# Vision tower on eight cores: step sizes in two channel halves, the last keys ahead of the last values, and bias rows spread over the partitions by PE

## The chip, the cores and the metric

The kernel runs on the 8 cores of one Trainium2 chip (cores 0 to 3 on one die, 4 to 7 on the other). The metric is the time on the device in microseconds, that of the slowest core. In the profile PE is TensorE, DVE is VectorE, ACT is ScalarE, POOL is GpSimd, SP the engine that issues most transfers.

## The reference, cut to what matters

64 images are cut into 64 patches each. Every patch position `n` has its own key, query and value matrices (768 x 192), so 64 x 3 matrices, 113 MB in fp32, are read once. Attention is between the 64 images at one patch position. A layer norm and a projection of the patch follow, then a chain of five linear layers (folded by the kernel into one matrix), a softmax over channels, then a selective scan along the 65 tokens (class token first), then a quantised linear layer.

```python
q = jnp.einsum('bnf,nfd->bnd', flat, Wq) + bq      # k, v alike, with bk and bv
scores = jnp.einsum('bnd,cnd->nbc', q, k) / jnp.sqrt(jnp.float32(ATT))
attn = jnp.einsum('nbc,cnd->bnd', jax.nn.softmax(scores, axis=-1), v)
...
delta = jax.nn.softplus(jnp.einsum('bld,ed->ble', x, Wd) + bd)
Bt = jnp.einsum('bld,nd->bln', x, WB)
Ct = jnp.einsum('bld,nd->bln', x, WC)
A_d = jnp.exp(-delta[..., None] * lam)
B_d = delta[..., None] * Bt[:, :, None, :]
h = a * h + b          # along the tokens
out = jnp.einsum('blk,dk->bld', flat, Wout) + bout
...
out = acc_i32.astype(jnp.float32) * jnp.float32(EFF_SCALE) + bias
```

`delta`, the step sizes, has 192 channels per token; `lam` has 16 states per channel.

## The kernel before

Each core owns 8 of the 64 images and writes their output. Since attention is between all images, each core computes keys and values of all 64 images, and queries of its own 8. So every core reads all the weights: 139 MB.

**The stream.** Patches go in 32 pairs. SP's queue loads into a ring of three pair slots, for each pair, the keys' and queries' weights (`wkq`, two transfers of 1152 KB) and the values' weights (`wv`, two of 576 KB), and for every second pair the patches (768 KB). A slot is loaded anew when PE is done with it (`kq_done`, `v_done`). `load_values(n - 1)` is issued behind the keys of pair n, at the end ahead of them (lines 365 to 414).

**The order.** `schedule()` writes one list, ORDER, and each engine walks through it and does its share of each step. For each pair it has the keys in three parts, the values of the pair before in three parts, and between them the attention steps (`turn`, `score`, `place`, `mix`). PE's value matmuls write one PSUM bank, `ps_v`, which ACT copies out (`copy_v`) before the next pair's values begin.

**The groups.** Sixteen patch tokens of the 8 own images fill 128 rows and make a group; four such groups, and group 0 with the class token. `group_hooks()` lists a group's chain: centre, turn, project, soften, step bias, token turn, step size and split, stack, then seven batches of channel tiles through spread, decay, scan, read and output, then quantise, the last linear layer and the store. The hooks of groups 0 to 3 are dealt out between the steps of later pairs; those of the last group stand at the end, behind the last pair.

**Step sizes.** PE multiplies the turned tokens `xsT` by Wd into `ps_w[1]` (two halves of 96 channels side by side), and by WB and WC into `ps_w[2]` (`step_size`). ACT makes softplus of it in three functions and copies B and C to `bc_rep` (`split`, lines 788 to 793). VectorE forms `delta` and splits it into three bf16 parts (lines 975 to 984), ACT copies the pieces of the first two parts into `d_stack`, VectorE those of the third (lines 803, 990). `spread_steps` multiplies `d_stack` by a 0/1 matrix, so that each step size stands on the 16 rows of its states: 24 tiles of 8 channels in seven batches of 2, 4, 4, 4, 4, 4 and 2. Tiles 12 to 23 are the second channel half. The three PSUM banks `ps_w` take the batches in turn. Per batch VectorE makes the scan's input (line 1010), ACT the decay factors (line 813), VectorE the scan (line 1018) and the product with C (line 1026), PE the output.

**Bias rows.** `bout` and `bffn` are broadcast from DRAM over 128 partitions at the start, 96 KB each, on ACT's queue with six other small transfers; all eight share the semaphore `small_loaded`, for which PE's fold of the linear layers waits. The values' bias `bv` is loaded once for each group into `bv_ring`, 128 rows of 768 B (96 KB), on SP's queue.

## Time and profile before

| | |
|---|---|
| three runs | 472.4, 473.12, 472.91 us; median 472.91 |
| the profiled execution | 476.41 us; span of its slowest core, 0: 474.9 us |
| spans of cores 0 to 7 | 474.9, 474.4, 470.9, 471.8, 469.9, 470.6, 473.1, 472.0 us |
| busy on core 0 | PE 392.0 us (83%), DVE 135.2 (28%), ACT 106.8 (22%), POOL 25.4 (5%) |
| DMA on core 0 | 139.22 MB in 23862 packets, mean 293 GB/s |
| granted clock of PE | 0.924 of full speed over the span of core 0 |

The span is from the first to the last instruction of a core; the execution's time is 1.5 us more. A row of the timeline has the start, the duration, the instruction and, in brackets, how long its engine had stood idle and what released it; a group of like instructions stands in one row, with its count behind the x. The trace counts each fp32 matmul as two.

### The profile page before, as it was taken

The numbers are of one execution on the slowest core, as the hardware profiler recorded it, in microseconds if no ns is written. First come the engines' busy times: TensorE is split into PE (matmuls) and PEld (weight loads), VectorE is DVE, ScalarE is ACT, GpSimd is POOL, SyncE is SP. The second block draws the span as 40 slices with busy tenths as digits, with TensorE's granted clock in tenths as the row PEclk, the third lists the DMA queues.
The fourth block names the chain that finished last, engine by engine and source line by source line (L and its number), as shares of the span: only waits on it lengthen the run. The fifth ranks groups of instructions, "written<-read, shape, count | busy, mean of one in ns | idle before, by whom it ended". The sixth has DMA issues, their size and how long they took to land.

```text
span 474.9 us, 10965 instructions; the slowest of 8 cores (469.9 to 474.9 us)
## 1 busy us (share of the span) xinstructions
PE 392.0 (83%) x4520; PEld 292.8 (62%) x4520; DVE 135.2 (28%) x384; ACT 106.8 (22%) x356; POOL 25.4 (5%) x94
## 2 busy tenths in 40 slices
PE   0979999698986879998668989997589899987494
PEld 0979977466654557776435767765357577755372
DVE  4000011013220237520001457300013492101394
ACT  1021111014201144121001353111013431111450
POOL 0000000010000100010010100100101001100000
PEclk9989999899997998999778899999789899999558
DMA  7999999999999999999999999999999999980000
GB/s 196 271 326 329 321 336 330 325 332 332 332 330 330 337 326 338 329 332 334 333 325 332 338 328 340 330 332 331 327 332 331 345 335 333 329 285 25 1 1 8
DMA packets 23862, 139.22 MB, mean 293 GB/s; under 512 B 2867, under 2 KB 4166, under 8 KB 15238
## 3 DMA queue, kind: packets, MB, share of 16 engines
q1 hardware_dynamic: 22576, 137.44, 87.7%
q10 hardware_dynamic: 1238, 1.09, 1.0%
q8 instruction: 37, 0.61, 0.5%
q14 instruction: 11, 0.09, 0.1%
HBM read 138.12 MB, written 0.40 MB: 292 GB/s over the span
## 4 chain that ended last, share of the span: by engine, by line
DMA 39%; PE 38%; SPq 7%; DVE 7%; issue 3%; ACT 3%; POOL 2%; ACTq 1%; POOLq 0%; DVEq 0%
DMA ring<-in_wkq 33%; PE ps_w L419 13%; PE ps_kq L419 9%; PE ps_o L419 7%; DMA bffn_bc<-in_bffn 5%; PE ps_v L419 5%; SPq L401 3%; SPq L413 2%; DVE work L1018 2%; ACT d_stack L803 2%; PE ps_mix L419 2%; SPq L372 2%; PE ps_att L419 1%; DVE work L1026 1%; PE ps_att L533 1%
## 5 line engine op out<-in xcount | busy, mean ns | idle before, releaser
L419 PE MATMUL ps_kq<-ring,xring 128*8 128x96 f32 (+1 forms) x2304 | 124.3, 298 | 35.5 <-DMA ring<-in_wkq 35.2
L419 PEld LDWEIGHTS ps_kq<-ring,xring 128*8 128x8 f32 (+1 forms) x2304 | 93.4, 114 | 54.7 <-issue 47.8
L419 PE MATMUL ps_v<-ring,xring 128*64 128x192 f32 x768 | 85.1, 343 | 2.0 <-DMA ring<-in_wv 1.3
L419 PEld LDWEIGHTS ps_v<-ring,xring 128*64 128x64 f32 x768 | 47.5, 138 | 25.8 <-issue 18.8
L922 DVE TENSOR_TENSOR kT_sb<-ps_att,p 96x256 f32<-96x256 f32 x32 | 13.4, 420 | 165.7 <-PE ps_att L533 165.7
L419 PE MATMUL ps_o<-wout,work 128*128 128x192 f32 (+1 forms) x240 | 44.1, 348 | 1.9 <-DVE work L1026 1.7
L813 ACT ACTIVATE work<-ps_w,neglam 128x128 f32<-128x128 f32 (+1 forms) x120 | 32.4, 347 | 35.3 <-DVE work L1010 35.3
L419 PEld LDWEIGHTS ps_o<-wout,work 128*128 128x128 f32 (+1 forms) x240 | 34.0, 179 | 5.8 <-DVE work L1026 4.3
L1018 DVE TENSOR_TENSOR_SCAN work<-work 128x544 f32<-128x544 f32 (+3 forms) x35 | 33.3, 952 | 0.0
L754 ACT ACTIVATE prob<-ps_att,smax 40x64 f32<-40x64 f32 x32 | 9.9, 308 | 84.6 <-DVE smax L933 84.6
L765 ACT ACTIVATE probT<-ps_att 128x16 f32<-128x16 f32 x32 | 5.9, 183 | 100.6 <-PE ps_att L419 100.6
L1010 DVE TENSOR_TENSOR work<-ps_w,bc_rep 128x512 f32<-128x512 f32 (+3 forms) x35 | 18.0, 515 | 23.0 <-PE ps_w L419 23.0
L419 PE MATMUL ps_w<-ring 128*128 128x192 f32 x72 | 14.4, 371 | 12.1 <-DMA ring<-in_w3t 12.1
L743 ACT ACTIVATE kq_sb<-ps_kq 128x288 f32<-128x288 f32 x32 | 13.1, 411 | 40.2 <-PE ps_kq L419 40.2
L419 PEld LDWEIGHTS ps_w<-ring 128*128 128x128 f32 x72 | 14.2, 223 | 12.1 <-issue 12.1
L419 PE MATMUL ps_w<-d_stack,stack_spread 96*128 96x128 bf16 (+1 forms) x120 | 13.0, 232 | 10.3 <-ACT d_stack L803 9.9
L419 PE MATMUL ps_mix<-v_sb,probT 128*32 128x193 f32 x64 | 17.3, 354 | 1.7 <-ACT v_sb L749 1.3
L419 PEld LDWEIGHTS ps_w<-d_stack,stack_spread 96*128 96x128 bf16 x120 | 8.3, 108 | 16.6 <-issue 15.9
L1026 DVE TENSOR_TENSOR work<-work,bc_rep 128x512 f32<-128x512 f32 (+3 forms) x35 | 18.3, 523 | 0.3
L1124 POOL COPY xown<-xring 128x96 f32<-128x96 f32 x32 | 7.6, 269 | 197.6 <-DMA xring<-in_x 132.1
L533 PE MATMUL ps_att<-ident,kq_sb 128*96 128x128 f32 x96 | 17.1, 286 | 0.5 <-ACT kq_sb L743 0.5
L419 PE MATMUL ps_att<-kT_sb,qT_sb 96*8 96x64 f32 x256 | 13.0, 220 | 2.3 <-issue 1.6
(144 smaller groups left out, 324.0 us busy)
## 6 DMA issues: line engine op xcount, KB each, us to landing
ring<-in_wkq SPq DMA_DIRECT2D x64, 1152.0 KB, 27.3
ring<-in_wv SPq DMA_DIRECT2D x64, 576.0 KB, 27.1
xring<-in_x SPq DMA_DIRECT2D x16, 768.0 KB, 28.0
ring<-in_w3t SPq DMA_DIRECT2D x3, 768.0 KB, 12.6
work<-in_w2t SPq DMA_DIRECT2D x1, 2304.0 KB, 23.7
wout<-in_w1t SPq DMA_DIRECT2D x1, 2304.0 KB, 30.2
wout<-in_wout SPq DMA_DIRECT2D x1, 2304.0 KB, 24.8
ring<-in_w SPq DMA_DIRECT2D x1, 576.0 KB, 6.4
```

The costliest lines, as they stand in the source:

```text
L372: sp.dma_start(ring[:, at + i * PIECE // 2:at + (i + 1) * PIECE // 2], a["wv"][n, i]).then_inc(v_loaded[n % RING][i], 16)
L401: sp.dma_start(ring[:, at:at + PIECE], a["wkq"][n, i]).then_inc(kq_loaded[n % RING][i], 16)
L413: sp.dma_start(bv_ring[0:g.M, g.g % 2, :], a["bv"][OWN * (g.t0 - 1):OWN * (g.t0 - 1) + g.M, :]).then_inc(bv_loaded[g.g % 2], 16)
L419: return nc.tensor.matmul(o, l, r, start=start, stop=stop, skip_group_check=True)
L533: last = nc.tensor.transpose(ps_att[0:DH, i * 128:(i + 1) * 128], kq_sb[:, i * DH:(i + 1) * DH], ident[:, :])
L743: fn(kq_sb[:, :], ps_kq[:, 0:D + DH], ACT.Copy).wait_op(kq_done, n + 1, "sem-ge").then_inc(kq_copied, 1)
L754: fn(prob[:, :], ps_att[0:SR, SCORE], ACT.Exp, scale=ATT_SCALE, bias=smax[:, 1:2]).wait_op(score_bias, n + 1, "sem-ge").then_inc(weighed, 1)
L813: last = fn(segments(a_buf, g, j, j + 1)[:, :, 1:], ps_w[i % 3][:, (j - j0) * g.M:(j - j0 + 1) * g.M].rearrange("p (b t) -> p b t", t=g.T) ...
L922: v.tensor_tensor(kT_sb[:, :, :, :].rearrange("p h e c -> p (h e) c"), ps_att[0:DH, 0:256].rearrange("p (i c) -> p i c", c=NB), bk[:, n, : ...
L1010: v.tensor_tensor(in_tiles(segments(db_buf, g, j0, j1)[:, :, 1:]), rep, b, ALU.mult).wait_op(rep_ps, g.b0 + i + 1, "sem-ge").then_inc(inpu ...
L1018: v.tensor_tensor_scan(h_buf[:, j0 * w:j1 * w], a_buf[:, j0 * w:j1 * w], db_buf[:, j0 * w:j1 * w], 0.0, ALU.mult, ALU.add).wait_op(decay_r ...
L1026: v.tensor_tensor(y_buf[:, j0 * g.M:j1 * g.M].rearrange("p (j b t) -> p j b t", t=g.T, b=OWN), in_tiles(segments(h_buf, g, j0, j1)[:, :, 1 ...
```

## The change

**Step sizes.** The work on step sizes is done by channel halves. The two halves have PSUM banks of their own (`STEP_BANKS`, `BC_BANKS`; the second half takes `ps_o`), PE makes the first half of Wd's product and B, then the second half and C, and signals after each. ACT's softplus of the first half, its parts on VectorE and its pieces in `d_stack` come at the old place; the softplus of the second half follows the first batch's decays, its split and stack stand with the second batch (`SECOND_HALF`). The parts and the low pieces of the second half are made by POOL (`split_second_half`). PE waits for the pieces that a tile needs, not for the whole stack.

**Last pair.** `schedule()` puts the keys of pair 31 ahead of the values of pair 30, and SP issues them in that order.

**Bias rows.** `bout` and `bffn` come as one row each, `bv` once for all groups as 64 rows. PE multiplies a row by ones, or a group's 16 rows by a 0/1 matrix, into the free half of `ps_v`, and ACT copies the result to `bout_bc`, `bffn_bc` or `bv_bc`. `attnT` now shares its memory with `xsT`.

In the diff the lines taken out of `step_size`, `spread_steps`, `split` and `stack` are left out; they stand in the kernel above.

```diff
+SECOND_HALF = (0, 1, 1)
...
-    hooks += [["token_turn"], ["step_size", "split"]] + 0 * wait + [["stack"]]
+    hooks += [["token_turn"], ["step_size", "softplus", "split"]] + 0 * wait + [["stack"]]
+    second = {at: [] for at in SECOND_HALF}
+    for at, step in zip(SECOND_HALF, ("softplus", "split", "stack")):
+        second[at].append((step, 1))
     for i in range(g.nb + SCAN_LAG + OUTPUT_LAG):
         step = [("spread", i), ("scan", i - SCAN_LAG), ("decay", i), ("read", i - SCAN_LAG),
                 ("output", i - SCAN_LAG - OUTPUT_LAG)]
         hooks.append([(name, j) for name, j in step if 0 <= j < g.nb])
+        hooks[-1] += second.get(i, [])
         hooks += 0 * wait if g is not GROUPS[-1] else []
     hooks += [["quantise"]] + 2 * wait + [["quant_turn"], ["ffn", "finish"], ["store"]]
...
     last = ends[final]
-    for part in range(3):
-        order.append(("v", part, final - 1))
-        if part == 1:
-            order.append(("place", 0, final - 1))
-            order.append(("mix", 0, final - 2))
-        hook()
-    order.append(("copy_v", 0, final - 1))
     order.append(("kq", 0, final))
     hook()
-    order.append(("mix", 0, final - 1))
+    order.append(("place", 0, final - 1))
     order.append(("kq", 1, final))
     order.append(("copy_kq", 0, final))
+    order.append(("mix", 0, final - 2))
+    hook()
+    order.append(("v", 0, final - 1))
+    order.append(("turn", 0, final))
+    hook()
+    order.append(("v", 1, final - 1))
+    order.append(("score", 0, final))
+    hook()
+    order.append(("v", 2, final - 1))
+    order.append(("copy_v", 0, final - 1))
+    order.append(("place", 0, final))
     order.append(("v", 0, final))
-    order.append(("turn", 0, final))
+    order.append(("mix", 0, final - 1))
     order.append(("v", 1, final))
-    order.append(("score", 0, final))
     order.append(("v", 2, final))
     order.append(("copy_v", 0, final))
-    order.append(("place", 0, final))
     order.append(("mix", 0, final))
...
         small = [
-            (p128[:, :], a["p128"]), (p96[:, :], a["p96"]), (rows1[:, :], a["rows1"]), (rows2[:, :], a["rows2"]),
+            (p128[:, :], a["p128"]), (p96[:, :], a["p96"]), (rows1, a["rows1"]), (rows2, a["rows2"]),
             (w8i[:, :, :], a["w8"]), (e_sb[0:OWN, :], a["cls"].partition_broadcast(OWN)),
-            (bout_bc[:, :], a["bout"].partition_broadcast(128)), (bffn_bc[:, :], a["bffn"].partition_broadcast(128))]
+            (bout_row, a["bout"].partition_broadcast(1)), (bffn_row, a["bffn"].partition_broadcast(1))]
...
                 if n < NPAIR:
                     if n == RING - 1:
...
+                if n not in (0, RING):
                     load_values(n - 1)
                 if n == RING - 1:
                     sp.wait_ge(fold_ps, 3 * KT)
                     sp.dma_start(wout[:, :, :], a["wout"]).then_inc(wout_loaded, 16)
                     sp.wait_ge(weff_ps, 1)
                     load_values(n)
-                if n < NPAIR and n == GROUP_OF[n].p0:
-                    g = GROUP_OF[n]
-                    if g.g > 2:
-                        sp.wait_ge(attn_ready, g.g - 2)
-                    sp.dma_start(bv_ring[0:g.M, g.g % 2, :],
-                                 a["bv"][OWN * (g.t0 - 1):OWN * (g.t0 - 1) + g.M, :]).then_inc(bv_loaded[g.g % 2], 16)
+                if n == 1:
+                    sp.dma_start(bv_rows, a["bv"].rearrange("(g t b) d -> t g b d", g=len(GROUP_PAIRS), b=OWN)[:, :, 0, :]).then_inc(
+                        bv_loaded, 16)
...
+            def spread_row(index, source, row):
+                pe.wait_ge(rows_copied, index)
+                mm(ps_v[:, D:2 * D], source, row, True, True)
             def values(n, part):
                 if part == 0 and n:
                     pe.wait_ge(v_copied, n)
+                if part == 0 and n < 2:
+                    spread_row(n, ones1, (bout_row, bffn_row)[n])
+                elif part == 0 and n == GROUP_OF[n].last - 3:
+                    if n == 4:
+                        pe.wait_ge(by_token_ready, 1)
+                        pe.wait_ge(bv_loaded, 16)
+                    spread_row(GROUP_OF[n].g + 1, by_token, bv_rows[:, GROUP_OF[n].g - 1, :])
...
             def step_halves(g):
-                return [ps_w[1][0:DH, h * g.M:(h + 1) * g.M] for h in range(2)]
+                return [bank[0:DH, 0:g.M] for bank in STEP_BANKS]
...
             def step_size(g):
                         last = mm(halves[h], wd[:, k, h * DH:(h + 1) * DH], tokens[k], False, k == 1)
                         if h == k == 0:
                             last.wait_op(xsT_ready, g.g + 1, "sem-ge")
+                    last.then_inc(wd_ps, 1)
                     for k in range(2):
+                        last = mm(BC_BANKS[h][:, 0:g.M], wbc[:, k, h, :, :].rearrange("p c n -> p (c n)"), tokens[k],
                                   k == 0, k == 1)
+                    last.then_inc(bc_ps, 1)
...
             def spread_steps(g, i):
                 if g.g == 0:
                     pe.wait_ge(spread_ready, 3)
+                if 1 <= i <= 2:
+                    pe.wait_ge(bc_ready, 2 * g.g + i)
                 if i >= 3:
                     pe.wait_ge(decay_ready, g.b0 + i - 2)
                 j0, j1 = g.batches[i]
                 for j in range(j0, j1):
                     h, jj = divmod(j, NT // 2)
                     third, q = divmod(jj, QUAD // CT)
+                    if q == 0 or j == j0:
+                        pe.wait_ge(high_stacked[h], 6 * g.g + (3, 4, 6)[third])
+                        pe.wait_ge(low_stacked[h], 3 * g.g + third + 1)
                     cols = slice((j - j0) * g.M, (j - j0 + 1) * g.M)
                     at = (third * 2 + h) * g.M
+                    last = mm(REP_BANKS[i % 3][:, cols], stack_spread[:, q, :], d_stack[:, at:at + g.M], True, True)
                 last.then_inc(rep_ps, 1)
...
+                if n < 2:
+                    fn((bout_bc, bffn_bc)[n][:, :], ps_v[:, D:2 * D], ACT.Copy).wait_op(v_done, n + 1, "sem-ge").then_inc(rows_copied, 1)
+                elif n == g.last - 3:
+                    act.wait_ge(attn_ready, g.g - 1)
+                    fn(bv_bc[:, :], ps_v[:, D:2 * D], ACT.Copy).wait_op(v_done, n + 1, "sem-ge").then_inc(rows_copied, 1)
                 fn(v_sb[:, n - g.p0, 0:D], ps_v[:, 0:D], ACT.Copy).wait_op(v_done, n + 1, "sem-ge").then_inc(v_copied, 1)
...
+            def soft_plus(g, h):
+                c, cols = 2 * g.g + h + 1, slice(h * g.M, (h + 1) * g.M)
                 if g.g:
+                    act.wait_ge(delta_ready, 2 * g.g)
+                fn(dexp[:, cols], STEP_BANKS[h][0:DH, 0:g.M], ACT.Abs).wait_op(wd_ps, c, "sem-ge").then_inc(abs_ready, 1)
+                fn(dexp[:, cols], dexp[:, cols], ACT.Exp, scale=-1.0).wait_op(abs_ready, c, "sem-ge").then_inc(dexp_ready, 1)
+                fn(dexp[:, cols], dexp[:, cols], ACT.Ln, bias=1.0).wait_op(dexp_ready, c, "sem-ge").then_inc(dln_ready, 1)
+                if g.g and h == 0:
                     act.wait_ge(y_ready, g.b0)
+                fn(bc_rep[:, cols], BC_BANKS[h][:, 0:g.M], ACT.Copy).wait_op(bc_ps, c, "sem-ge").then_inc(bc_ready, 1)
+            def stack(g, h):
+                if g.g and h == 0:
                     act.wait_ge(rep_ps, g.b0)
+                for part, third in ((0, 0), (0, 1), (1, 0), (1, 1), (0, 2), (1, 2)):
+                    if third == 0:
+                        act.wait_ge((part0_ready, part1_ready)[part][h], g.g + 1)
+                    at = (third * 2 + h) * g.M
+                    fn(d_stack[QUAD * part:QUAD * (part + 1), at:at + g.M],
+                       d_part[QUAD * third:QUAD * (third + 1), part, h * g.M:(h + 1) * g.M], ACT.Copy).then_inc(high_stacked[h], 1)
...
+            def split(g, h):
+                c, cols = 2 * g.g + h + 1, slice(h * g.M, (h + 1) * g.M)
+                if g.g and h == 0:
                     dve.wait_ge(rep_ps, g.b0)
+                v.scalar_tensor_tensor(delta[:, cols], STEP_BANKS[h][0:DH, 0:g.M], 0.0, dexp[:, cols], ALU.max,
+                                       ALU.add).wait_op(dln_ready, c, "sem-ge").then_inc(delta_ready, 1)
+                if h == 1:
+                    return
+                v.tensor_copy(d_part[:, 0, cols], delta[:, cols]).wait_op(delta_ready, c, "sem-ge").then_inc(part0_ready[0], 1)
                 v.tensor_tensor(delta[:, cols], delta[:, cols], d_part[:, 0, cols],
+                                ALU.subtract).wait_op(part0_ready[0], g.g + 1, "sem-ge").then_inc(rest_ready[0], 1)
+                v.tensor_copy(d_part[:, 1, cols], delta[:, cols]).wait_op(rest_ready[0], g.g + 1, "sem-ge").then_inc(part1_ready[0], 1)
                 v.tensor_tensor(d_part[:, 2, cols], delta[:, cols], d_part[:, 1, cols],
+                                ALU.subtract).wait_op(part1_ready[0], g.g + 1, "sem-ge").then_inc(parts_ready[0], 1)
+                dve.wait_ge(parts_ready[0], g.g + 1)
                 for third in range(3):
+                    at = third * 2 * g.M
+                    v.tensor_copy(d_stack[2 * QUAD:3 * QUAD, at:at + g.M],
+                                  d_part[QUAD * third:QUAD * (third + 1), 2, cols]).then_inc(low_stacked[0], 1)
...
+            def split_second_half(g):
+                cols = slice(g.M, 2 * g.M)
+                if g.g:
+                    pool.wait_ge(high_stacked[1], 6 * g.g)
+                p.tensor_copy(d_part[:, 0, cols], delta[:, cols]).wait_op(delta_ready, 2 * g.g + 2, "sem-ge").then_inc(part0_ready[1], 1)
+                p.tensor_tensor(delta[:, cols], delta[:, cols], d_part[:, 0, cols],
+                                ALU.subtract).wait_op(part0_ready[1], g.g + 1, "sem-ge").then_inc(rest_ready[1], 1)
+                p.tensor_copy(d_part[:, 1, cols], delta[:, cols]).wait_op(rest_ready[1], g.g + 1, "sem-ge").then_inc(part1_ready[1], 1)
+                p.tensor_tensor(d_part[:, 2, cols], delta[:, cols], d_part[:, 1, cols],
+                                ALU.subtract).wait_op(part1_ready[1], g.g + 1, "sem-ge").then_inc(parts_ready[1], 1)
+                pool.wait_ge(parts_ready[1], g.g + 1)
+                if g.g:
+                    pool.wait_ge(rep_ps, g.b0)
+                for third in range(3):
+                    at = (third * 2 + 1) * g.M
+                    p.tensor_copy(d_stack[2 * QUAD:3 * QUAD, at:at + g.M],
+                                  d_part[QUAD * third:QUAD * (third + 1), 2, cols]).then_inc(low_stacked[1], 1)
+                    pool.wait_ge(low_stacked[1], 3 * g.g + third + 1)
```

SP's queue at its end, before (`ring<-in_wkq` are keys' and queries' weights, `ring<-in_wv` values'):

```order
L390 DMA xring<-in_x 128x1536
L401 DMA ring<-in_wkq 128x2304 x2
L372 DMA ring<-in_wv 128x1152 x4
L401 DMA ring<-in_wkq 128x2304 x2
L372 DMA ring<-in_wv 128x1152 x2
```

and with the change:

```order
L405 DMA xring<-in_x 128x1536
L414 DMA ring<-in_wkq 128x2304 x2
L387 DMA ring<-in_wv 128x1152 x2
L414 DMA ring<-in_wkq 128x2304 x2
L387 DMA ring<-in_wv 128x1152 x4
```

The last two transfers of keys have moved ahead of two transfers of values.

PE at the last pair, before, from the first half of its keys on (`ps_kq` are keys and queries, `ps_v` values, `ps_att` scores, `ps_mix` the weighted values):

```order
L419 MATMUL ps_kq<-ring,xring 64x192 x6
L419 MATMUL ps_kq<-ring,xring 8x96 x12
L419 MATMUL ps_mix<-v_sb,probT 32x193
L419 MATMUL ps_kq<-ring,xring 64x192 x6
L419 MATMUL ps_kq<-ring,xring 8x96 x12
L419 MATMUL ps_v<-ring,xring 64x192 x6
L533 MATMUL ps_att<-ident,kq_sb 96x128 x3
L419 MATMUL ps_v<-ring,xring 64x192 x2
L419 MATMUL ps_att<-kT_sb,qT_sb 8x64 x4
L419 MATMUL ps_v<-ring,xring 64x192 x4
L419 MATMUL ps_att<-pick,prob 64x16 x2
L419 MATMUL ps_mix<-v_sb,probT 32x193
L587 MATMUL ps_w<-ident,attn 96x128 x2
```

and with the change:

```order
L429 MATMUL ps_kq<-ring,xring 64x192 x6
L429 MATMUL ps_kq<-ring,xring 8x96 x12
L429 MATMUL ps_att<-pick,prob 64x16 x2
L429 MATMUL ps_kq<-ring,xring 64x192 x6
L429 MATMUL ps_kq<-ring,xring 8x96 x12
L429 MATMUL ps_mix<-v_sb,probT 32x193
L429 MATMUL ps_v<-ring,xring 64x192 x4
L555 MATMUL ps_att<-ident,kq_sb 96x128 x3
L429 MATMUL ps_v<-ring,xring 64x192 x4
L429 MATMUL ps_att<-kT_sb,qT_sb 8x64 x4
L429 MATMUL ps_v<-ring,xring 64x192 x4
L429 MATMUL ps_att<-pick,prob 64x16 x2
L429 MATMUL ps_v<-ring,xring 64x192 x6
L429 MATMUL ps_mix<-v_sb,probT 32x193
L429 MATMUL ps_v<-ring,xring 64x192 x6
L429 MATMUL ps_mix<-v_sb,probT 32x193
```

The 12 value matmuls of pair 30 and a mix have moved behind the last keys, between the steps of pair 31's scores.

ACT in the last group, before, from its functions of the step sizes to its last decay (line 813 is the decay):

```order
L788 ACTIVATE dexp<-ps_w 96x256
L789 ACTIVATE dexp<-dexp 96x256
L790 ACTIVATE dexp<-dexp 96x256
L793 ACTIVATE bc_rep<-ps_w 128x256
L803 ACTIVATE d_stack<-d_part 32x256 x6
L813 ACTIVATE work<-ps_w,neglam 128x8x16 x24
```

and with the change (lines 818 to 820 are the functions, 842 the decay):

```order
L818 ACTIVATE dexp<-ps_w 96x128
L819 ACTIVATE dexp<-dexp 96x128
L820 ACTIVATE dexp<-dexp 96x128
L823 ACTIVATE bc_rep<-ps_w 128x128
L833 ACTIVATE d_stack<-d_part 32x128 x6
L842 ACTIVATE work<-ps_w,neglam 128x8x16 x2
L818 ACTIVATE dexp<-ps_o 96x128
L819 ACTIVATE dexp<-dexp 96x128
L820 ACTIVATE dexp<-dexp 96x128
L823 ACTIVATE bc_rep<-ps_w 128x128
L842 ACTIVATE work<-ps_w,neglam 128x8x16 x4
L833 ACTIVATE d_stack<-d_part 32x128 x6
L842 ACTIVATE work<-ps_w,neglam 128x8x16 x18
```

Each instruction has half the columns, and the second half stands behind the first batch's decays.

## Rows read from the trace of the kernel before

**Rows 1.** The view of the cores: span and granted clock of the slowest core.

```profile
core 0: 474.9 us, clock 0.924
```

**Rows 2.** Windows: us, busy us by engine (count), clock, DMA share, GB/s.

```profile
30.00:420.00 390.00, 341.19 (x4167) 251.85 (x4165) 105.01 (x308) 87.97 (x298) 21.75 (x76) 0.94 1.00 331
424.00:428.00 4.00, 2.41 (x24) 1.47 (x26) 0.00 (x0) 0.51 (x2) 0.00 (x0) 1.00 0.49 200
```

**Rows 3.** ACT's DMA queue, 0 to 30 us: packets, MB, engines' time.

```profile
q10 hardware_dynamic: 678, 0.69, 10.9%
```

**Rows 4.** Windows, from 14 to 18 us, columns as in rows 2.

```profile
14.00:18.00 4.00, 4.00 (x17) 4.00 (x16) 0.00 (x0) 0.00 (x0) 0.00 (x0) 1.00 0.95 179
```

**Rows 5.** Timeline of PE in the fold: start, us, instruction [idle before].

```profile
29.36 0.82 PE L419 MATMUL ps_o<-ring,p 128*1 128x192 f32 x12 [2.79 <-DMA bffn_bc<-in_bffn]
```

**Rows 6.** SP's last issues, lines 401 and 372: duration ns, start, us to landing.

```profile
L401 SPq DMA_DIRECT2D ring<-in_wkq x1: 602/602/602, 406.8 to 406.8; - x1
...
DMA to landing us min/median/max: 23.4/23.4/23.4
...
L372 SPq DMA_DIRECT2D ring<-in_wv x1: 328/328/328, 411.9 to 411.9; - x1
...
DMA to landing us min/median/max: 19.7/19.7/19.7
...
L372 SPq DMA_DIRECT2D ring<-in_wv x1: 794/794/794, 412.3 to 412.3; - x1
...
DMA to landing us min/median/max: 20.7/20.7/20.7
```

**Rows 7.** Timeline of PE, from 422 to 437 us.

```profile
422.49 1.20 PE L419 MATMUL ps_v<-ring,xring 128*64 128x192 f32 x12 [0.63 <-ACT v_sb L749]
...
430.38 1.81 PE L419 MATMUL ps_kq<-ring,xring 128*64 128x192 f32 x36 [0.64 <-DMA ring<-in_wkq]
...
434.71 0.87 PE L419 MATMUL ps_v<-ring,xring 128*64 128x192 f32 x8
...
436.29 0.49 PE L419 MATMUL ps_mix<-v_sb,probT 128*32 128x193 f32 x2 [0.37 <-ACT probT L765]
```

**Rows 8.** Timeline of all engines, from 443 to 457 us.

```profile
443.68 2.15 PE L419 MATMUL ps_w<-xsT,p 96*96 96x128 f32 x8 [0.47 <-ACT xsT L780]
...
445.65 2.04 PE L419 MATMUL ps_w<-xsT,wbc 96*128 96x128 f32 x8
...
447.18 0.42 DVE L975 SCALAR_TENSOR_TENSOR delta<-ps_w,dexp 96x256 f32<-96x256 f32 x1 [4.16 <-ACT dexp L790]
...
448.15 2.56 ACT L803 ACTIVATE d_stack<-d_part 32x256 bf16<-32x256 bf16 x6
...
450.86 1.23 PE L419 MATMUL ps_w<-d_stack,stack_spread 96*128 96x128 bf16 x10 [3.16 <-ACT d_stack L803]
...
452.38 0.72 DVE L1018 TENSOR_TENSOR_SCAN work<-work 128x272 f32<-128x272 f32 x1
...
453.72 1.14 ACT L813 ACTIVATE work<-ps_w,neglam 128x128 f32<-128x128 f32 x4 [0.16 <-DVE work L1010]
453.94 1.28 DVE L1018 TENSOR_TENSOR_SCAN work<-work 128x544 f32<-128x544 f32 x1
...
455.14 0.66 DVE L1010 TENSOR_TENSOR work<-ps_w,bc_rep 128x512 f32<-128x512 f32 x1
...
456.32 1.28 DVE L1018 TENSOR_TENSOR_SCAN work<-work 128x544 f32<-128x544 f32 x1
```

**Rows 9.** POOL's instructions by line and form: count, busy us, mean ns, idle before.

```profile
L1124 POOL COPY xown<-xring 128x96 f32<-128x96 f32 x32 | 7.6, 269 | 197.6 <-DMA xring<-in_x 132.1 <-PE ps_w L419 65.5
```

**Rows 10.** Timeline of core 1, POOL and VectorE, at 264 us.

```profile
264.45 0.63 POOL L1124 COPY xown<-xring 128x96 f32<-128x96 f32 x2 [0.44 <-DMA xring<-in_x]
...
264.54 0.42 DVE L969 SCALAR_TENSOR_TENSOR resid<-e_sb,z_stat,bout_bc 128x192 f32<-128x192 f32 x1
```

137 lines of the change are left out of this document (55 added, 82 removed).

## The prediction

> **What bounds the kernel now.** I read the view of the cores first, then the windows, then the landings of the last pair, then the timeline behind the last transfer. The slowest core sets the time: core 0 with 474.9 us [rows 1]. From 30 to 420 us its 16 DMA engines are busy all the time at 331 GB/s while PE works 341 of 390 us, so the stream of weights is the bound; after 424 us it runs out [rows 2]. What follows is a serial tail of some 44 us in which hardly a byte moves: the last keys land at 406.8 + 23.4 = 430.2 us, the last values at 411.9 + 19.7 = 431.6 and 412.3 + 20.7 = 433.0 us [rows 6], then PE finishes pair 31 [rows 7], then the last group of 16 tokens runs its step sizes, scan and feed-forward alone [rows 8]. So the time is the end of the stream, plus PE's work behind it, plus the chain of one group. The same work of groups 1 to 3 lies beside the stream and costs nothing while PE keeps some slack.
>
> All positions are on core 0 of the profiled execution, 476.41 us. It lies 3.5 us above the median of the three runs, 472.91; the difference that I work out is taken from the median.
>
> **1. Bias rows.** Removed: two broadcasts of 96 KB on ACT's queue at the start, and four loads of 96 KB on SP's. Added: one load of 48 KB and two rows of 768 B. That is 589,824 - 50,688 = 539,136 B less. At the stream's 331 GB/s [rows 2] it is worth 1.6 us, the lower end. All these are packets of 768 B, and small ones cost more: in the first 30 us ACT's queue took 10.9% of the engines' time for 0.69 MB [rows 3], so 3.27 us / 0.69 MB = 4.7 us per MB against 3.0 for the stream; at that price 0.54 MB is worth 2.6 us. The upper end: between 14 and 18 us, with the broadcasts under way, the engines are busy for 0.95 of the time but move 179 GB/s [rows 4]; against 331 that is 0.61 MB or 1.8 us lost, and if the broadcasts are the whole reason, it comes back too: 4.4 us. I take **2.5 us**, next to ACT's queue's own price, since the kind of packet is the same. SP's four issues go too, but SP is not late: a transfer lands 20 to 23 us after its issue [rows 6], all of it queue. PE's wait of 2.79 us for a broadcast before the bias rows of the fold [rows 5] ends sooner; that is worth nothing, since the DMA engines are busy without a gap from 30 us on, whatever PE does then. In the place of the loads PE gets six matmuls of 128x192 and ACT six copies. PE's idle 49 of 390 us [rows 2] covers them; without that cover they would cost 6 x 0.49 = 2.9 us (a mix is as large [rows 7]).
>
> The Trainium skill (HBM Reference, section Specifications (TRN2)) gives a core about 358 GB/s when both cores of a domain stream, so that bytes, not packets, count; by it this term would be an estimated 1.5 us and the sum 471.0.
>
> **2. Last keys ahead of values.** SP now issues the keys of pair 31 before the values of pair 30. Two halves of values land 1.4 us apart at the end of the stream (431.6, 433.0) [rows 6], so the last keys come 2 x 1.4 = 2.8 us sooner, at 427.4. But the values of pair 30, which PE had worked off before the last keys came, now stand behind them in PE's queue. Before, from the start at the last keys to the end of the last mix: 430.38 to 436.78, 6.4 us [rows 7]. Added: the values of pair 30, 24 matmuls as the trace counts them (each fp32 product twice), three steps of 8; such a step shows as 0.87 us with its pipelined end [rows 7], I take 0.8, so 2.4 us; the wait for the copy of the values, 0.63 us [rows 7], since one bank holds them; a mix, 0.35 without its pipelined end. That is 3.4 us, of which 0.4 fills the wait of 0.37 that stood before the last mix [rows 7]. So 3.0 us more work behind keys that come 2.8 us sooner: **a loss of 0.2 us**. Ends: if PE were never late, the tail would hang on the last values at 433.0: the 12 matmuls that need them (1.20 us [rows 7]), a copy of 0.4 and a mix of 0.49 give 435.1 instead of 436.8, a gain of 1.7; if PE waits once more for a copy, about 0.4, a loss of 0.6.
>
> **3. Step sizes in two halves.** Before: PE works from 443.68 to 447.69 on both projections, ScalarE's three functions end in a delta at 447.18, VectorE splits it in three parts, ACT copies six pieces (2.56 us), and the first spread starts at 450.86 [rows 8]. Now the first half's step sizes are done after a quarter of PE's 4 us, at 444.7. With half the columns I take 0.29 us for an ACT instruction (a decay of 128 columns: 1.14 / 4 [rows 8]) and 0.31 for a stack copy instead of 0.43: functions until 445.7, delta, parts and low stack on VectorE until 447.4, the first three stack copies until 447.4. PE ends its projections at 447.7, so the first spread starts there, **3.1 us sooner**.
>
> Not all of it stays. ACT's queue then holds the first two decays (0.6), the three functions of the second half (0.9) and its copy, ahead of the next decays; VectorE has the second delta ahead of the first scan. That delta can start only at 450.2, the scan follows at 450.5 instead of 452.38 [rows 8]: **1.9 us** left. Then the second half's parts and its low stack are seven dependent instructions on POOL. A copy of 96 columns takes 0.27 us there [rows 9], so I take 0.35 each at 128 and 0.07 between; the fifth, the first that PE needs, would end at 452.6, in time for the fourth batch, which is the first to need the second half. With ACT's six second-half copies ahead of its third decays, 1.5 us would be left.
>
> But POOL would not run free. On core 1 POOL's two copies (each 0.27, so 0.54 as a pair) took 0.63 us when VectorE held an instruction with two SBUF inputs, resid, from 264.54 to 264.96 [rows 9, 10]: the second ended only after VectorE's. Of VectorE's instructions here, the scan (1.28 us) and the read of states have two SBUF inputs; the input product reads PSUM. So I let POOL's first instruction wait for the first scan, the third for the first read, the fourth for the second scan: its first stack copy ends at 454.2, PE spreads until 454.5, the fourth input starts at 454.6 instead of 455.14 and the third scan at 455.8 instead of 456.32 [rows 8]. **0.5 us** is left, with 0.1 for the shorter steps around it **0.6 us**. Ends: 1.9 gained, 0.3 lost (if POOL's instructions take 0.5 us each and lose every time). What is late next is VectorE, which from the second full scan on runs 2.38 us per batch without a break (453.94 to 456.32 [rows 8]) and is untouched.
>
> The Trainium skill (SBUF — State Buffer, section SBUF: two separate sides) says that VectorE and GpSimd share a pair of ports as an exclusive lock, held for a whole instruction, when VectorE has two SBUF inputs. The trace agrees as far as 0.63 us for two copies instead of 0.54 goes; without the lock this term would be the 1.5 us and the sum 469.1.
>
> **Sum.** -2.5 + 0.2 - 0.6 = -2.9 us: 476.41 becomes 473.5, and the median 472.91 becomes **470.0 us**.
>
> **Rivals.**
> A, all three parts pay: POOL finds its gaps (1.5) and the order is worth its 1.7: -2.5 - 1.7 - 1.5 = -5.7, 467.2 us. For it: between scans the input product (0.66 us [rows 8]) reads PSUM and leaves POOL a gap in every batch. Against it: PE's added 3.4 us, all of it in rows.
> B, the bias rows were hidden: the stream's end hangs on its slowest engine, not on the bytes. Then 0 + 0.2 - 0.6 = -0.4, 472.5 us, no change. For it: the stream fades (0.49 busy from 424 to 428 us [rows 2]) instead of stopping; against it: every engine carried its share of the small packets.
> C, slower: in groups 1 to 3 PE's queue stands at the fourth batch's spread, waiting for POOL's chain, with keys and values of the stream behind it. With each of five instructions behind a scan that is 5 x (1.28 + 0.35) = 8 us. PE's slack decides: from 424 to 428 us it is idle 1.6 of 4 us [rows 2] and before the last keys 0.64 [rows 7], 2.2 in all. A stall in the third group above 2.2 us moves the end by the rest; above 5.1 us the kernel is slower than before. At 8 us: -2.9 + 5.8 = +2.9, 475.8 us. Against it: VectorE has gaps between batches there, and the first half comes sooner.
>
> **How the numbers follow.** The forecast has 0.6, A 0.2, B 0.12, C 0.08. What a measurement of this kernel can tell from no change is about 0.2%, 0.95 us. Of the forecast's own span (2.5 may be 1.6 to 4.4, the order 1.7 gained to 0.6 lost, the halves 1.9 gained to 0.3 lost) some 0.04 lies above 471.96. Faster: 0.56 + 0.2 + 0.04 from B and C together = 0.80; same: 0.03 + 0.08 + 0.03 = 0.14; slower: 0.01 + 0.05 = 0.06. The range takes in A with 0.8 us more of the first term, 466.4, and B, 472.5; outside lie C and the far ends.
>
> **What would show it.** Right: 0.54 MB less in the totals and the last values landing about 2.5 us sooner; PE without a wait for a transfer between the last keys and the last mix, some 9 us; the first spread about 4.1 us after the first step-size matmul instead of 7.2 (443.68 to 450.86 [rows 8]); POOL's second-half instructions longer than 0.35 us beside scans; VectorE idle before its fourth input. Wrong: if the stream ends at the same moment, step 1 fails; if PE waits for the last values, step 2; if POOL's seven take 3 us in all, step 3's lock. The forecast as a whole is wrong if the time is above 472.5 or below 466.4.

## The result, and the profile after

The change takes 470.01 us (median of 20 runs, 468.75 to 474.98) where the kernel before takes 473.94 (20 runs, 472.37 to 477.11): ratio 0.9927, 95% interval 0.9909 to 0.9945, so 3.5 us faster (2.6 to 4.3). The ratio is worked out from the single runs; the two medians alone would give 0.9917. The forecast was 2.9 us faster. The execution that was profiled is a slower one, 473.03 us, whose cores 4 to 7 had a granted clock of 0.84 to 0.86 over the whole span, so what follows reads core 0 where it names no mean, and slow runs are left out of every ratio below.

The view of the cores, to be set beside [rows 1]:

```profile
core 0: 464.5 us, clock 0.918
...
core 5: 471.5 us, clock 0.847
```

The page of the change: packets and bytes of the whole span, and ACT's queue. Before it was 23862 packets and 139.22 MB.

```profile
DMA packets 23084, 138.70 MB, mean 294 GB/s; under 512 B 2789, under 2 KB 3386, under 8 KB 14458
...
q10 hardware_dynamic: 954, 0.89, 0.7%
```

778 packets and 0.52 MB are gone; the diff takes out 0.54. Windows of core 0, columns as in [rows 2, 4]:

```profile
14.00:18.00 4.00, 4.00 (x26) 4.00 (x25) 0.76 (x3) 0.00 (x0) 0.00 (x0) 1.00 1.04 336
30.00:420.00 390.00, 350.27 (x4269) 257.15 (x4267) 104.25 (x312) 95.98 (x347) 31.80 (x104) 0.93 0.99 332
```

Between 14 and 18 us the engines move 336 GB/s where they moved 179 [rows 4]; in the long stretch 332 where it was 331. On the mean of the eight cores it is 342 GB/s from 12 to 24 us, where it was 288. What the stream gains lies mostly in the first microseconds. The last issues of keys (line 414) and values (line 387), beside [rows 6]:

```profile
L414 SPq DMA_DIRECT2D ring<-in_wkq x1: 668/668/668, 391.3 to 391.3; - x1
...
DMA to landing us min/median/max: 25.0/25.0/25.0
...
L387 SPq DMA_DIRECT2D ring<-in_wv x1: 668/668/668, 402.4 to 402.4; - x1
...
DMA to landing us min/median/max: 20.6/20.6/20.6
```

The last keys land at 391.3 + 25.0 = 416.3 us, before it was 430.2; the last values at 402.4 + 20.6 = 423.0, before 433.0. Averaged over the eight cores (and over cores 0 to 3 alone) the last values land at 423.9 us, before, over all eight, at 430.2: 6.3 us sooner, where the forecast had 2.5. One profile of a run that was 2.5 us above its kernel's median overstates it; the experiments settle it below. PE behind the last keys, beside [rows 7]:

```profile
416.50 1.81 PE L429 MATMUL ps_kq<-ring,xring 128*64 128x192 f32 x36 [0.89 <-DMA ring<-in_wkq]
...
418.92 0.87 PE L429 MATMUL ps_v<-ring,xring 128*64 128x192 f32 x8 [0.29 <-DMA ring<-in_wv]
...
421.31 0.87 PE L429 MATMUL ps_v<-ring,xring 128*64 128x192 f32 x8
...
422.81 1.20 PE L429 MATMUL ps_v<-ring,xring 128*64 128x192 f32 x12 [0.30 <-ACT v_sb L779]
...
424.38 1.20 PE L429 MATMUL ps_v<-ring,xring 128*64 128x192 f32 x12
426.01 0.51 PE L429 MATMUL ps_mix<-v_sb,probT 128*32 128x193 f32 x2 [0.43 <-ACT v_sb L779]
```

The order is the one forecast. From its start on the last keys to the end of the last mix PE takes 426.52 - 416.50 = 10.0 us; 9.4 was forecast. It waits for a transfer once, 0.29 us, for the copy of the values twice, 0.30 and 0.43. The tail, beside [rows 8]:

```profile
433.49 1.23 PE L429 MATMUL ps_w<-xsT,p 96*96 96x128 f32 x4 [0.47 <-ACT xsT L810]
...
437.63 0.95 PE L429 MATMUL ps_w<-d_stack,stack_spread 96*128 96x128 bf16 x6
...
440.20 0.71 DVE L1049 TENSOR_TENSOR_SCAN work<-work 128x272 f32<-128x272 f32 x1
440.34 0.65 POOL L1163 CAST d_part<-delta 96x128 bf16<-96x128 f32 x1 [8.45 <-DVE delta L1011]
...
441.56 0.29 POOL L1166 CAST d_part<-delta 96x128 bf16<-96x128 f32 x1
...
442.05 1.52 DVE L1049 TENSOR_TENSOR_SCAN work<-work 128x544 f32<-128x544 f32 x1
442.61 1.87 POOL L1174 COPY d_stack<-d_part 32x128 bf16<-32x128 bf16 x3 [0.19 <-POOL d_part L1167]
...
443.80 0.37 PE L429 MATMUL ps_w<-d_stack,stack_spread 96*128 96x128 bf16 x2 [2.35 <-POOL d_stack L1174]
...
444.14 0.98 PE L429 MATMUL ps_o<-resid,by_row 128*128 128x192 f32 x2
...
445.41 1.28 DVE L1049 TENSOR_TENSOR_SCAN work<-work 128x544 f32<-128x544 f32 x1
```

The first spread starts 4.14 us after the first step-size matmul, where it was 7.18: 3.0 us sooner (forecast 3.1). The first scan starts 6.71 after it instead of 8.70: 2.0 sooner (1.9). POOL's first cast takes 0.65 us beside VectorE's first scan, its second cast of the same size 0.29; the low stack of three copies takes 1.87, of which the first, beside the second scan, takes 1.04 and the other two 0.29 each; PE waits 2.35 us for it. The third scan starts 11.92 after the first step-size matmul instead of 12.64: 0.7 sooner (0.5). Up to here the times came as forecast. Then the residual's product (444.14) and the outputs still stand behind that wait in PE's queue, and this is where the forecast stops being right.

### The profile page after: what moved, and what is told of

It is laid out like the page before. It is cut to its first block, busy times and chain, and to the rows that moved or that the text cites. A ratio compares the mean times of both kernels' runs of the same rounds, so it can differ in the third digit from the quotient of the medians.

```text
span 471.5 us, 11269 instructions; the slowest of 8 cores (464.5 to 471.5 us)
## 1 busy us (share of the span) xinstructions
PE 417.4 (89%) x4532; PEld 308.0 (65%) x4532; DVE 135.0 (29%) x391; ACT 115.6 (25%) x412; POOL 38.5 (8%) x129
## 4 chain that ended last, share of the span: by engine, by line
PE 64%; DMA 25%; DVE 3%; ACT 2%; issue 2%; POOL 2%; SPq 1%; POOLq 0%; ACTq 0%
DMA ring<-in_wkq 23%; PE ps_kq L429 17%; PE ps_w L429 17%; PE ps_v L429 11%; PE ps_o L429 11%; PE ps_mix L429 3%; PE ps_att L429 3%; DMA ring<-in_w3t 2%; PE ps_att L555 2%; ACT d_stack L833 1%; PE ps_w L609 1%; POOL d_part L1163 1%; SPq L414 1%; DVE work L1049 1%; DVE work L1059 0%
## 5 line engine op out<-in xcount | busy, mean ns | idle before, releaser
L429 PE MATMUL ps_kq<-ring,xring 128*8 128x96 f32 (+1 forms) x2304 | 130.0, 306 | 17.5 <-DMA ring<-in_wkq 17.0
L429 PEld LDWEIGHTS ps_kq<-ring,xring 128*8 128x8 f32 (+1 forms) x2304 | 96.2, 117 | 38.0 <-issue 27.7
L429 PE MATMUL ps_v<-ring,xring 128*64 128x192 f32 x768 | 93.8, 371 | 0.4 <-ACT v_sb L779 0.4
L429 PEld LDWEIGHTS ps_v<-ring,xring 128*64 128x64 f32 x768 | 51.0, 148 | 26.7 <-issue 17.6
L429 PE MATMUL ps_o<-wout,work 128*128 128x192 f32 (+1 forms) x240 | 48.4, 371 | 0.1
L429 PEld LDWEIGHTS ps_o<-wout,work 128*128 128x128 f32 (+1 forms) x240 | 38.1, 196 | 2.8 <-issue 1.3
L1041 DVE TENSOR_TENSOR work<-ps_w,bc_rep 128x512 f32<-128x512 f32 (+3 forms) x35 | 18.2, 520 | 23.2 <-PE ps_w L429 23.1
L768 ACT ACTIVATE kq_sb<-ps_kq 128x288 f32<-128x288 f32 x32 | 13.2, 412 | 38.8 <-PE ps_kq L429 38.8
L555 PE MATMUL ps_att<-ident,kq_sb 128*96 128x128 f32 x96 | 18.5, 306 | 3.0 <-ACT kq_sb L768 3.0
L555 PEld LDWEIGHTS ps_att<-ident,kq_sb 128*96 128x96 f32 x96 | 9.6, 131 | 13.3 <-issue 8.0
L833 ACT ACTIVATE d_stack<-d_part 32x128 bf16<-32x128 bf16 (+1 forms) x60 | 17.2, 287 | 2.3 <-POOL d_part L1166 0.8
## 6 DMA issues: line engine op xcount, KB each, us to landing
work<-in_w2t SPq DMA_DIRECT2D x1, 2304.0 KB, 20.6
```

Source lines behind the costliest of these rows:

```text
L429: return nc.tensor.matmul(o, l, r, start=start, stop=stop, skip_group_check=True)
L555: last = nc.tensor.transpose(ps_att[0:DH, i * 128:(i + 1) * 128], kq_sb[:, i * DH:(i + 1) * DH], ident[:, :])
L768: fn(kq_sb[:, :], ps_kq[:, 0:D + DH], ACT.Copy).wait_op(kq_done, n + 1, "sem-ge").then_inc(kq_copied, 1)
L833: fn(d_stack[QUAD * part:QUAD * (part + 1), at:at + g.M], d_part[QUAD * third:QUAD * (third + 1), part, h * g.M:(h + 1) * g.M], ACT.Copy). ...
L1041: v.tensor_tensor(in_tiles(segments(db_buf, g, j0, j1)[:, :, 1:]), rep, b, ALU.mult).wait_op(rep_ps, g.b0 + i + 1, "sem-ge").then_inc(inpu ...
```

## The experiments

Times are medians in device microseconds; each ratio is to the kernel before, run in the same set, on the same chip. It took 474.28 us in set A, 471.82 in B and 471.70 in C, so runs are compared within their set. Every kernel that has only a part of the change also has its supporting edits (one tile for the small rows, `attnT` in the memory of `xsT`, new constants); order alone has them too, and is not told from the kernel before. "The tail" is the time from the second instruction of the last mix (0.18 us after its row's start) to the end of a core's span.

| set | kernel | median us | ratio to before | 95% interval | tails of the 8 cores |
|---|---|---|---|---|---|
| A | bias rows alone | 468.67 | 0.9884 | 0.9861 to 0.9907 | 38.3 to 38.8 |
| A | order alone | 473.87 | 0.9989 | 0.9968 to 1.0010 | 38.4 to 38.8 |
| A | halves alone | 474.07 | 0.9996 | 0.9973 to 1.0018 | 37.9 to 39.1 |
| A | change with the old order | 469.46 | 0.9905 | 0.9878 to 0.9931 | 38.2 to 39.2 |
| B | the change | 467.33 | 0.9921 | 0.9898 to 0.9944 | 38.2 to 39.4 |
| B | change with whole step sizes | 467.81 | 0.9919 | 0.9889 to 0.9948 | 38.3 to 38.7 |
| B | single rows at the start alone | 468.88 | 0.9942 | 0.9920 to 0.9963 | 38.2 to 38.7 |
| B | one load of bv alone | 470.17 | 0.9975 | 0.9953 to 0.9997 | 38.2 to 38.9 |
| C | the change | 468.27 | 0.9935 | 0.9910 to 0.9959 | 38.3 to 39.5 |
| C | bias rows alone | 466.97 | 0.9902 | 0.9874 to 0.9931 | 38.4 to 38.9 |
| C | residual ahead of the fourth spread | 466.31 | 0.9892 | 0.9863 to 0.9921 | 37.9 to 38.8 |
| C | without POOL's chain | 466.28 | 0.9888 | 0.9862 to 0.9914 | 36.9 to 37.8 |

### The three parts one by one

Theory P is the prediction's sum. Rival R was formed from the two profiles: the bias rows are worth far more, and the other two parts give some of it back.

**Bias rows alone**: the kernel before with the hunks on `small`, `spread_row`, `copy_v` and the one load of `bv`.

```diff
-            (bout_bc[:, :], a["bout"].partition_broadcast(128)), (bffn_bc[:, :], a["bffn"].partition_broadcast(128))]
+            (bout_row, a["bout"].partition_broadcast(1)), (bffn_row, a["bffn"].partition_broadcast(1))]
...
+                if n == 1:
+                    sp.dma_start(bv_rows, a["bv"].rearrange("(g t b) d -> t g b d", g=len(GROUP_PAIRS), b=OWN)[:, :, 0, :]).then_inc(
+                        bv_loaded, 16)
```

> Only the bias rows are changed; order of the last pair and step sizes as before. Theory P (the prediction's terms): 2.5 us faster than before, ratio 0.995; the last values land 2.5 us sooner than before, averaged over the cores. Rival R (read from the two profiles: stream's end 6.3 us sooner on the mean of the cores): the bias rows alone are worth 5 to 6 us, ratio 0.988 to 0.990, 3 to 4 us of it before 60 us and about 0.9 us at each of the later loads of 96 KB.

Measured 0.9884, 5.5 us faster (4.4 to 6.6): R's price holds, P's falls. Averaged over the cores, the last values land at 423.9 us. In the three profiles of kernels with the old bias rows (before, order alone, halves alone) that is 430.2, 427.0 and 428.6, mean 428.6: the stream ends 4.7 us sooner.

**Order alone**: the kernel before with the new end of `schedule()`.

```diff
-                if n == NPAIR - 1:
-                    load_values(n - 1)
...
-                if n not in (0, RING, NPAIR - 1):
+                if n not in (0, RING):
                     load_values(n - 1)
```

> Only the order of the last pair is changed. Theory P: 0.2 us slower, ratio 1.000; last mix ends 9.4 us after PE starts on the last keys. Rival R: what the bias rows give beyond 3.5 us is taken back here, 1.5 to 2.5 us slower, ratio 1.003 to 1.005, with PE's 10 us behind the last keys and a fallen clock on some cores while PE waits for them. Rival A of the prediction: 1.7 us faster, ratio 0.996.

Measured 0.9989 (0.9968 to 1.0010): no difference, as P had it; R and A are not borne out, though A's 0.996 lies only just outside. From the landing of the last keys to the last mix it is 9.4 to 9.7 us on six cores, 10.1 and 11.3 on the other two; with the old order 6.2 (bias rows alone, seven of eight cores).

**Halves alone**: the kernel before with `soft_plus`, `split`, `stack` by halves, `split_second_half` and the hooks.

```diff
-    hooks += [["token_turn"], ["step_size", "split"]] + 0 * wait + [["stack"]]
+    hooks += [["token_turn"], ["step_size", "softplus", "split"]] + 0 * wait + [["stack"]]
...
+        hooks[-1] += second.get(i, [])
```

> Only the step sizes are made in two halves. Theory P: 0.6 us faster, ratio 0.9987, from the first step-size matmul to the last instruction 0.6 us less than before (31.2 us on core 0 of before). Rival A: 1.5 us faster, 0.997. Rival C: PE's queue stands behind POOL's chain in groups 1 to 3 and the kernel is slower, ratio above 1.002.

Measured 0.9996 (0.9973 to 1.0018), which does not tell 0.6 us from nothing. The tails tell more: three cores have 37.9 to 38.1 us, five have 38.6 to 39.1, mean 38.51, where the kernel before has 38.4 to 39.1, mean 38.65. Rival C is not there: its ratio above 1.002 lies outside the interval, and the last values land at 428.6 us on the mean of the cores, before at 430.2.

**The change with the old order**: the diff with the old end of `schedule()` and of SP's queue put back.

```diff
+                if n == NPAIR - 1:
+                    load_values(n - 1)
...
-                if n not in (0, RING):
+                if n not in (0, RING, NPAIR - 1):
```

> The change with the last pair in the old order: bias rows and halves. Theory P: 3.1 us faster than before, ratio 0.9935, 0.2 us better than the whole change. Rival R: 5 to 6 us faster, ratio 0.988 to 0.989, clearly better than the whole change (0.9927).

Measured 0.9905. That is 1.0 us below the first result of the whole change (0.9927), but the intervals overlap (0.9878 to 0.9931 and 0.9909 to 0.9945): what the order costs inside the change stays open. P's 0.9935 lies just outside the interval, R's 0.988 to 0.989 inside.

### Where the bias rows' gain is made

**The change once more**, with no edit.

> The whole change once more, to be set beside the parts on one chip. If the parts add (bias rows alone 0.9884, order alone 0.9989, halves alone 0.9996), it should come out at 0.987 on these runs; if order and halves take part of the gain back once the stream ends sooner, at 0.991 to 0.994 as in its first 20 runs.

Measured 0.9921, in the second range. In this set the bias rows' two halves come to 0.9917 (below), so its times alone don't show that something is taken back. The tails do: 38.2 to 39.4 us, where the three other kernels of the set stay under 39.0.

**The change with whole step sizes**: the diff without the hunks on halves.

```diff
-                return [bank[0:DH, 0:g.M] for bank in STEP_BANKS]
+                return [ps_w[1][0:DH, h * g.M:(h + 1) * g.M] for h in range(2)]
```

> The change with whole step sizes: bias rows and order. Theory P: 0.6 us slower than the whole change. Theory H (halves gain nothing, since PE at the lower clock is late for the fifth batch): equal to or up to 0.5 us faster than the whole change, tail from the last mix to the end 38.4 to 38.8 us on every core, where the halves have either 38.2 or 39.1.

Measured 0.9919 against 0.9921: the halves gain nothing here. The tails are as theory H has them, 38.3 to 38.7 us on every core, against 38.2 on three cores and 39.2 to 39.4 on five for the whole change in the same set.

**Single rows at the start alone**: the kernel before with `bout` and `bffn` as rows, and the four loads of `bv` kept.

```diff
-            (bout_bc[:, :], a["bout"].partition_broadcast(128)), (bffn_bc[:, :], a["bffn"].partition_broadcast(128))]
+            (bout_row, a["bout"].partition_broadcast(1)), (bffn_row, a["bffn"].partition_broadcast(1))]
```

> Only the two broadcasts at the start become single rows; the four loads of 96 KB stay, order and step sizes as before. If the gain of 5.5 us is made at the start: 3.5 to 4 us faster than before, ratio 0.992, no stretch between 14 and 22 us with less than 300 GB/s on the mean of the cores. Theory P (by ACT's queue's price): 0.9 us, ratio 0.998.

Measured 0.9942: 2.7 us faster (1.7 to 3.8), three times P's 0.9 and less than the 3.5 to 4 of the other expectation. Window of core 0, columns as in [rows 2]:

```profile
14.00:18.00 4.00, 4.00 (x17) 4.00 (x17) 0.76 (x3) 0.00 (x0) 0.00 (x0) 1.00 1.05 352
```

352 GB/s, where the kernel before has 179 [rows 4]. On the mean of the eight cores it is 351 against 252, and 343 against 288 from 12 to 24 us.

**One load of bv alone**: the kernel before with `bv` loaded once, and the two broadcasts kept.

```diff
-                    sp.dma_start(bv_ring[0:g.M, g.g % 2, :],
-                                 a["bv"][OWN * (g.t0 - 1):OWN * (g.t0 - 1) + g.M, :]).then_inc(bv_loaded[g.g % 2], 16)
+                    sp.dma_start(bv_rows, a["bv"].rearrange("(g t b) d -> t g b d", g=len(GROUP_PAIRS), b=OWN)[:, :, 0, :]).then_inc(
+                        bv_loaded, 16)
```

> Only the four loads of 96 KB become one of 48 KB; the two broadcasts at the start stay, order and step sizes as before. If each load of 96 KB costs 0.5 us of the stream: 1.6 us faster, ratio 0.9966. If it costs only its bytes: 1.0 us, ratio 0.998. If they cost nothing and all lies at the start: ratio 1.000.

Measured 0.9975: 1.2 us faster (0.1 to 2.2), between the price by bytes (1.0) and the price by ACT's queue (1.6). With the broadcasts kept the dip stays, on core 0:

```profile
14.00:18.00 4.00, 4.00 (x21) 4.00 (x21) 0.00 (x0) 0.00 (x0) 0.00 (x0) 1.00 0.95 246
```

On the mean of the cores it is 287 GB/s from 12 to 24 us. So the broadcasts make the dip, and most of their price is the dip: 2.7 us for 0.2 MB, whose bytes are worth 0.6. The loads of `bv` have packets of the same size and cost some 0.3 us each, so the size of the packets alone is not the price; what in a broadcast slows the stream was not tested.

### What takes the halves' gain back

**The change as base of set C**, with no edit.

> The whole change, as the base of the other three runs on this chip: ratio 0.992 as in both earlier calls. From the last mix to the end of the span each core takes either 38.2 us (where the lower clock lasts 17.1 us) or 39.1 (where it lasts 20.5 us).

Measured 0.9935. The batches are counted from one here, seven in all; the input that the expectations call the fifth is that of the sixth batch. Two cores of this run show the split. Core 2, timeline from the last mix on; its tail is 39.5 us:

```profile
424.64 0.14 PEld L429 LDWEIGHTS ps_mix<-v_sb,probT 128*32 128x32 f32 x2 [0.78 <-ACT v_sb L779]
...
442.42 0.37 PE L429 MATMUL ps_w<-d_stack,stack_spread 96*128 96x128 bf16 x2 [2.35 <-POOL d_stack L1174]
...
442.76 0.98 PE L429 MATMUL ps_o<-resid,by_row 128*128 128x192 f32 x2
...
444.04 1.28 DVE L1049 TENSOR_TENSOR_SCAN work<-work 128x544 f32<-128x544 f32 x1
...
445.24 2.87 PE L429 MATMUL ps_o<-wout,work 128*128 128x192 f32 x8
...
447.90 0.63 PE L429 MATMUL ps_w<-d_stack,stack_spread 96*128 96x128 bf16 x4
...
448.58 0.69 DVE L1041 TENSOR_TENSOR work<-ps_w,bc_rep 128x512 f32<-128x512 f32 x1 [0.60 <-PE ps_w L429]
```

and its window at the lower clock, columns as in [rows 2]:

```profile
428.00:448.00 20.00, 12.25 (x52) 9.81 (x52) 13.07 (x27) 11.71 (x41) 4.58 (x11) 0.50 0.00 0
```

Core 6, with a tail of 38.3 us:

```profile
444.56 1.28 DVE L1049 TENSOR_TENSOR_SCAN work<-work 128x544 f32<-128x544 f32 x1
...
445.75 1.74 PE L429 MATMUL ps_o<-wout,work 128*128 128x192 f32 x8
...
447.32 0.39 PE L429 MATMUL ps_w<-d_stack,stack_spread 96*128 96x128 bf16 x4
...
448.40 0.67 DVE L1041 TENSOR_TENSOR work<-ps_w,bc_rep 128x512 f32<-128x512 f32 x1
```

and its windows:

```profile
428.00:446.00 18.00, 10.24 (x47) 7.82 (x48) 11.03 (x26) 10.57 (x37) 4.59 (x11) 0.53 0.00 1
446.00:448.00 2.00, 2.00 (x15) 1.94 (x15) 2.00 (x3) 1.14 (x4) 0.00 (x0) 0.95 0.00 0
```

On both cores POOL lets PE go at the same point, the third scan starts 19.2 us after the last mix, and PE starts the eight matmuls of the second output batch 1.2 us later. On core 2 the clock is still 0.5 of full speed (1.2 GHz), they take 2.87 us, the spread of the sixth batch behind them starts at 447.90, and VectorE stands 0.60 us before the input of that batch (448.58). On core 6 the clock has come back to full speed (0.95 in the window from 446), they take 1.74, and VectorE does not wait. The lower clock lasted 20.5 us on core 2 and 17.1 us on core 6. The input of the sixth batch starts 23.8 us after the last mix on core 2 and 23.1 on core 6; that is 0.7 of the 1.2 us between their tails, the rest comes in the last 8 us.

In the kernel before the lower clock lasted 20.5 us on every core too, without such a wait: there PE started the eight matmuls 0.13 us behind the third scan (456.32 [rows 8]), not 1.2.

```profile
456.45 2.93 PE L419 MATMUL ps_o<-wout,work 128*128 128x192 f32 x8 [0.31 <-DVE work L1026]
```

**Bias rows alone**, once more, as in set A.

> Bias rows alone, once more, now on the same chip as the whole change. If order and halves take back gain: 0.988, clearly faster than the whole change. If its first result (0.9884) was partly the chip: 0.9917, the sum of its two halves (0.9942 and 0.9975), no different from the whole change. Last mix to end 38.3 to 38.8 us on every core.

Measured 0.9902, 4.6 us faster (3.3 to 5.9), between the two expectations, and 1.3 us below the whole change beside it; the intervals overlap, so the times do not decide. Its tails are 38.4 to 38.9 us, mean 38.53, those of the whole change 38.3 to 39.5, mean 38.98.

**Residual ahead of the fourth spread**: one matmul of PE moved from the head of the first output batch to the place where PE waits for POOL.

```diff
+                if i == 3 and not g.narrow:
+                    pe.wait_ge(delta_ready, 2 * g.g + 2)
+                    pe.wait_ge(by_row_ready, 1)
+                    pe.wait_ge(resid_ready, g.g + 1)
+                    mm(ps_o[0:g.M, 0:D], by_row[:, :], resid[0:g.M, :], True, False)
                 if i >= 3:
                     pe.wait_ge(decay_ready, g.b0 + i - 2)
...
-                if i == 0 and not g.narrow:
-                    pe.wait_ge(by_row_ready, 1)
-                    pe.wait_ge(resid_ready, g.g + 1)
-                    mm(ps_o[0:g.M, 0:D], by_row[:, :], resid[0:g.M, :], True, False)
```

> The whole change, with PE's product of the residual moved from behind the fourth batch's spread to ahead of it, where PE waits for POOL. Theory H (at the lower clock PE, bunched behind its wait for POOL, is late for the fifth batch): PE is 1 us ahead, the fifth input starts 4.7 to 5.1 us after the fourth's (23.1 us after the last mix) on every core, and the cores at 39.1 us from last mix to end come down to 38.3; whole time 0.3 to 0.8 us less. Theory P (VectorE is next): nothing changes.

Measured 0.9892, 2.0 us below the change beside it. Core 0, whose tail is 37.9 us:

```profile
425.08 0.14 PEld L429 LDWEIGHTS ps_mix<-v_sb,probT 128*32 128x32 f32 x2 [0.78 <-ACT v_sb L780]
...
440.15 0.98 PE L429 MATMUL ps_o<-resid,by_row 128*128 128x192 f32 x2
...
442.87 0.37 PE L429 MATMUL ps_w<-d_stack,stack_spread 96*128 96x128 bf16 x2 [1.54 <-POOL d_stack L1175]
...
444.49 1.28 DVE L1050 TENSOR_TENSOR_SCAN work<-work 128x544 f32<-128x544 f32 x1
...
444.85 2.71 PE L429 MATMUL ps_o<-wout,work 128*128 128x192 f32 x8
...
446.87 1.28 DVE L1050 TENSOR_TENSOR_SCAN work<-work 128x544 f32<-128x544 f32 x1
...
447.40 0.39 PE L429 MATMUL ps_w<-d_stack,stack_spread 96*128 96x128 bf16 x4
...
448.07 0.67 DVE L1042 TENSOR_TENSOR work<-ps_w,bc_rep 128x512 f32<-128x512 f32 x1
...
449.25 1.29 DVE L1050 TENSOR_TENSOR_SCAN work<-work 128x544 f32<-128x544 f32 x1
```

The residual's 0.98 us now runs inside the wait. The outputs start sooner, the sixth spread starts at 447.40, and VectorE has its inputs without a wait: the third, fourth and fifth scans are 2.38 us apart. The input of the sixth batch starts 22.8 us after the last mix here; 23.1 was expected.

On core 0 the lower clock lasted 17.1 us, so core 2 of the change, with 20.5, is not its like. Core 5 is, with 20.5 us and a tail of 38.3:

```profile
443.96 2.87 PE L429 MATMUL ps_o<-wout,work 128*128 128x192 f32 x8
...
446.62 0.63 PE L429 MATMUL ps_w<-d_stack,stack_spread 96*128 96x128 bf16 x4
...
447.30 0.69 DVE L1042 TENSOR_TENSOR work<-ps_w,bc_rep 128x512 f32<-128x512 f32 x1
```

The eight matmuls take 2.87 us here too, and VectorE still does not wait: the input starts 22.9 us after the last mix. Theory H holds. The tails are 37.9 to 38.8 us, mean 38.14, 0.84 less than the change's, but five cores had the short stay at the lower clock here and two there. Cores of the same stay (table below) gain 0.4 and 0.7 us. The rest of the 2.0 us isn't explained: the intervals of the two ratios overlap, and in the two profiled executions the spans differ by 0.4 us in the mean and 1.4 on the slowest core.

**Without POOL's chain**: POOL's seven instructions on the second half are left out, so the values of channels 96 to 191 don't enter the step sizes.

```diff
-                elif step == "split":
-                    split_second_half(n)
...
-                    at = (third * 2 + h) * g.M
+                    at = third * 2 * g.M
```

> The whole change without POOL's seven instructions on the second half: PE's spread takes the first half's pieces for the second half, so the values of channels 96 to 191 are left out of the step sizes. Theory P (lock and chain on POOL take back 1.0 to 1.4 of the 1.9 us): the third full scan starts 1.5 us earlier than in before instead of 0.65, 18.4 us after the last mix instead of 19.25. Rival (VectorE's own work is what takes it back): 19.0 to 19.25. If theory H also holds, the gain at the end of the tail is smaller than at that scan, under 0.8 us.

Core 0, from the last mix:

```profile
425.80 0.14 PEld L429 LDWEIGHTS ps_mix<-v_sb,probT 128*32 128x32 f32 x2 [0.78 <-ACT v_sb L779]
...
441.77 1.28 DVE L1049 TENSOR_TENSOR_SCAN work<-work 128x544 f32<-128x544 f32 x1
...
441.94 0.37 PE L429 MATMUL ps_w<-d_stack,stack_spread 96*128 96x128 bf16 x2 [0.81 <-ACT d_stack L833]
...
444.15 1.28 DVE L1049 TENSOR_TENSOR_SCAN work<-work 128x544 f32<-128x544 f32 x1
```

The third scan starts 444.15 - 425.98 = 18.2 us after the last mix; 18.4 was expected by P, 19.0 or more by its rival, and with the chain it is 19.2. The second scan takes 1.28 us, where it takes 1.52 beside POOL (442.05 in the tail above). The tails are 36.9 to 37.8 us, mean 37.22: 1.8 us less than the change's, more than the 0.8 expected. But here the lower clock lasted 17.1 us on every core, and against the change's two cores of that stay it is 1.2 us. So the chain on POOL costs 1.0 us at the third scan and 1.2 at the end of the tail, over half of what the first scan had gained (2.0). Why all eight cores had the short stay isn't shown.

Mean tails of set C in us, by how long the lower clock lasted behind the last mix (number of cores):

| kernel | 17.1 us | 20.5 us |
|---|---|---|
| the change | 38.4 (2) | 39.2 (6) |
| bias rows alone | 38.4 (2) | 38.6 (6) |
| residual ahead of the fourth spread | 38.0 (5) | 38.5 (3) |
| without POOL's chain | 37.2 (8) | none |

## Why the prediction came out as it did

The total was close: 2.9 us forecast, 3.5 measured, 3.7 and 3.1 in sets B and C. That is luck in part, since one term was too small and another too good. The time itself, 470.01 us against 470.0, agrees that well by luck too: the kernel before came out at 473.94, 1.0 us above the 472.91 that the forecast started from. And the parts don't add up to the whole: the bias rows alone gave 5.5 and 4.6 us. Of what is taken back some 0.5 us stands in the tails of set C (38.98 against 38.53); the rest stays open, and the intervals overlap there.

**Step 1, bias rows, mis-sized.** Forecast 2.5 us, with ends 1.6 and 4.4; measured 5.5, 4.6, and as the sum of its two halves 3.9. The loads of `bv` were sized well (1.6 by ACT's queue's price, 1.2 measured, 0.1 to 2.2). The broadcasts were not: 0.9 us by that price, 2.7 measured. It was not the price of their kind of packet, as 410 KB of the queue's 0.69 MB is the load of `p`; and it has only the time that the packets themselves took, not what the stream lost beside them. The forecast had read that the engines were busy for 0.95 of the time between 14 and 18 us and moved 179 GB/s [rows 4], and put the 1.8 us of that dip only into its upper end. That window on core 0 is not the whole price either, as two of the eight cores, 4 and 7, hardly dip. From 12 to 24 us, on the mean of the cores, 288 instead of 343 GB/s are 0.66 MB, 2.0 us at 331 GB/s, and 2.6 us on the six cores that dip; with 0.6 for the broadcasts' own bytes that gives an estimate of 2.6 to 3.2 us. The Trainium skill (HBM Reference, section Specifications (TRN2)) gives a core about 358 GB/s when both cores of a domain stream; the estimate by bytes at that rate was 1.5 us, and the runs do not agree with it, at 3.9 to 5.5 us and 331 to 332 GB/s in the long stretch.

**Step 2, order: its terms right, its 0.2 us not resolved.** PE's work behind the last keys grew from 6.2 to 9.5 us, 3.3 where 3.0 was forecast. The last keys come 5.7 to 5.9 us before the last values (the change in sets B and C) instead of 2.8 to 3.1, so 2.8 us sooner, as forecast. On core 0 of the change PE waits once for a transfer, 0.29 us, where no such wait was forecast. The 0.2 us that it should cost is below what the run alone could show (0.9989, 0.9968 to 1.0010), and what it costs inside the change stays open.

**Step 3, halves: right up to the third scan, wrong behind it.** The first spread, the first scan and the third scan are within 0.2 us of the forecast. The waits on POOL add up as forecast, but fell elsewhere in part: the third and fourth instructions were to wait for the read and the second scan, but in the trace the third took 0.29 us and started before the read, and it was the fifth, 1.04 us, that ran beside the second scan. VectorE and POOL hold each other up: a cast takes 0.65 us beside a scan instead of 0.29, and a scan 1.52 beside POOL instead of 1.28 without its chain. The Trainium skill (SBUF — State Buffer, section SBUF: two separate sides) calls it an exclusive lock in which whichever starts first holds the pair of ports. The trace agrees in the order: the cast began 0.14 us behind the first scan, the second scan 0.13 us behind POOL's fourth instruction, and each time the later one was the long one.

What failed is the sentence that VectorE is late next and untouched. PE is late next: its output matmuls had stood behind the wait for POOL, and at 1.2 GHz eight of them take 2.87 us, longer than VectorE's batch of 2.38. The 0.6 us forecast is not there: against whole step sizes in the same set and with the same stay at the lower clock, the halves lose 0.2 to 0.7 us of the tail where it lasts 20.5 us (five of the change's eight cores in set B, six in C) and gain 0.0 to 0.4 where it lasts 17.1.

**The rivals.** A is not borne out: POOL's instructions did not fit into the gaps, and the order alone is not 1.7 us faster. B fell with the first run. C fell: the chain in groups 1 to 3 does not delay the stream. What the rivals lacked is a gain at the start of the stream larger than its bytes.

The lowest time of a kernel with the whole work is that of the change with the residual ahead of the fourth spread (0.9892 in set C, against 0.9935 for the change and 0.9902 for the bias rows alone in the same set); the intervals do not tell it from the bias rows alone.

## What to carry to other kernels

When transfers of small packets run beside a stream, read the rate of the window in which they run, on every core, not only the time that their own packets took: the bytes that the stream did not move there are most of the price. When a chain is made shorter, follow each engine's queue behind the new wait, at the clock that the rows show there, before calling any engine untouched. A matmul that needs nothing new belongs ahead of such a wait.

## What the runs showed that was not expected

Two broadcasts, each of one 768-byte row over 128 partitions, cost 2.7 us (1.7 to 3.8) of a stream of 331 GB/s, while their bytes are worth 0.6. The granted clock in the tail fell to 0.5 of full speed some 2 to 5 us after the last mix; it came back 17.1 us later on some cores and 20.5 us later on others of the same run. With the halves that difference was worth 0.8 to 1.1 us of the tail, with whole step sizes 0.2 to 0.4. What decides which of the two a core gets isn't shown.
